# First edge stage of a two-layer graph network: exponentials and weighted values in PSUM

### Which function is being tuned?

```python
m = x[src] + edge_attr_64
seg_max = segment_max(m, dst)
ex = exp(m - seg_max[dst])
denom = segment_sum(ex, dst)
agg = segment_sum(m * (ex / denom[dst]), dst)
x = layernorm(x + relu(agg @ W0.T + b0) + x)
...
# second layer: degree-normalised weighted sum over the same edges, PReLU, residual, layernorm
```

### What does the change do?

The tiles `ex` and `mex` in SBUF go. ScalarE's second Relu and its exponential are written back into the PSUM bank `m_p` that they read, VectorE's product `m * ex` is written there too, and both sum scans read their second operand from that bank. The transposes of the chunk two later, which write the same bank, wait for the sums of the earlier chunk in place of its exponentials.

```diff
-        ex = [ca.take(COLS) for _ in range(2)]
         dec = [ca.take(COLS) for _ in range(2)]
-        mex = [ca.take(COLS) for _ in range(2)]
...
                 nc.scalar.activation(dec[u], m_p[u][:, :], ACT.Relu)
-                nc.scalar.activation(ex[u], m_p[u][:, :], ACT.Relu, scale=-1.0).then_inc(S["relu_ready"], 1)
+                nc.scalar.activation(m_p[u][:, :], m_p[u][:, :], ACT.Relu, scale=-1.0).then_inc(S["relu_ready"], 1)
                 act.wait_ge(S["relu_ready"], c + 1)
                 nc.scalar.activation(dec[u], dec[u], ACT.Exp, scale=-1.0)
-                nc.scalar.activation(ex[u], ex[u], ACT.Exp, scale=-1.0).then_inc(S["exp_ready"], 1)
+                nc.scalar.activation(m_p[u][:, :], m_p[u][:, :], ACT.Exp, scale=-1.0).then_inc(S["exp_ready"], 1)
...
-                V.tensor_tensor_scan(run_den[u][:, 1:], dec[u], ex[u], run_den[1 - u][:, COLS:], ALU.mult, ALU.add).then_inc(S["den_ready"], 1)
-                V.tensor_tensor(mex[u], m_s[u], ex[u], ALU.mult).then_inc(S["mex_ready"], 1)
+                V.tensor_tensor_scan(run_den[u][:, 1:], dec[u], m_p[u][:, :], run_den[1 - u][:, COLS:], ALU.mult, ALU.add).then_inc(S["den_ready"], 1)
+                V.tensor_tensor(m_p[u][:, :], m_s[u], m_p[u][:, :], ALU.mult).then_inc(S["mex_ready"], 1)
                 dve.wait_ge(S["mex_ready"], c + 1)
-                V.tensor_tensor_scan(run_sum[u][:, 1:], dec[u], mex[u], run_sum[1 - u][:, COLS:], ALU.mult, ALU.add).then_inc(S["sum_ready"], 1)
+                V.tensor_tensor_scan(run_sum[u][:, 1:], dec[u], m_p[u][:, :], run_sum[1 - u][:, COLS:], ALU.mult, ALU.add).then_inc(S["sum_ready"], 1)
...
                 if not first(c):
-                    pe.wait_ge(S["exp_ready"], c - 1)
+                    pe.wait_ge(S["sum_ready"], c - 1)
```

### Where does the old version spend its time?

One profiled execution on the slowest core, in us unless ns is written; L12 is line 12 of the kernel. 1 busy time (PEld: TensorE's weight loads), 2 busy tenths in 40 slices (PEclk: granted clock), 3 DMA queues, 4 the chain that ended last, 5 costly groups with the idle time before them and its releaser, 6 DMA issues.

```text
span 1720.7 us, 57801 instructions
## 1 busy us (share of the span) xinstructions
PE 1064.2 (62%) x16281; PEld 862.5 (50%) x16281; DVE 1278.6 (74%) x3957; ACT 895.2 (52%) x2769; POOL 1231.8 (72%) x1243
## 2 busy tenths in 40 slices
PE   0556778777777778965550445454445548977775
PEld 0334667666566677854440444444444548752121
DVE  2447999998989999989991445455555559968998
ACT  0187676666666643358882333333333332348885
POOL 0777777777777507877776777777777755878886
PEclk9967888888888899989995666677666679989998
DMA  1224555555545443347772444444444444324443
GB/s 56 43 55 112 123 126 122 123 123 123 123 118 121 109 117 95 101 134 256 255 253 63 105 99 107 110 103 104 107 107 103 105 97 111 100 76 141 155 152 127
DMA packets 278230, 204.70 MB, mean 119 GB/s; under 512 B 94470, under 2 KB 246461, under 8 KB 278142
## 3 DMA queue, kind: packets, MB, share of 16 engines
q1 hardware_dynamic: 238078, 167.51, 34.0%
q0 software_dynamic: 25088, 25.74, 8.7%
q10 hardware_dynamic: 14976, 10.39, 2.3%
HBM read 125.39 MB, written 77.73 MB: 118 GB/s over the span
## 4 chain that ended last, share of the span: by engine, by line
POOL 28%; DVE 26%; issue 25%; PE 8%; ACT 4%; DVEq 4%; SPq 3%; DMA 2%; POOLq 1%; ACTq 0%
POOL work L570 21%; POOL work L520 4%; PE bank L1170 4%; DVE work L1098 3%; DVE work L1054 3%; DVE work L976 2%; POOL acc L311 2%; DVEq L306 2%; DVE onehot L941 2%; DVE work L1103 2%; DVE work L1059 2%; DVE work L1113 2%; DVE onehot L920 1%; DVE work L987 1%; DVE work L977 1%
## 5 line engine op out<-in xcount | busy, mean ns | idle before, releaser
L1170 PE MATMUL bank<-steprow,onehot 128*128 128x65 bf16 (+1 forms) x14208 | 587.4, 207 | 318.8 <-DVE onehot L920 295.8
L1170 PEld LDWEIGHTS bank<-steprow,onehot 128*128 128x128 bf16 x14208 | 558.3, 107 | 348.0 <-DVE acc L311 188.6
L520 POOL DMA_INDIRECT work<-in_x,idx_now x392 | 423.0, 1079 | 168.0 <-issue 112.0
L570 POOL DMA_INDIRECT work<-hs_dram,idx_now x392 | 379.3, 968 | 123.7 <-issue 119.2
L747 ACT ACTIVATE work<-work,ewe 128x64 f32<-128x64 f32 x392 | 98.9, 335 | 310.0 <-DMA work<-hs_dram,idx_now 310.0
L311 POOL TENSOR_TENSOR acc<-acc,work 128x260 f32 (+1 forms) x208 | 168.7, 811 | 120.7 <-ACT work L686 87.1
L920 DVE TENSOR_SCALAR onehot<-node_of,rel 128x512 bf16<-128x512 bf16 x768 | 252.9, 371 | 0.0
L948 DVE TENSOR_TENSOR work<-work 128x520 f32<-128x520 f32 x98 | 67.6, 690 | 226.9 <-ACT work L623 226.8
L311 DVE TENSOR_TENSOR acc<-acc,bank 128x260 f32 (+1 forms) x384 | 161.0, 419 | 62.4 <-issue 51.7
L941 DVE TENSOR_SCALAR onehot<-node_of,rel 128x512 bf16<-128x512 bf16 x416 | 202.6, 564 | 1.8 <-PE bank L1170 1.1
L686 ACT ACTIVATE work<-bank 128x260 f32<-128x260 f32 (+1 forms) x208 | 78.2, 386 | 158.6 <-PE bank L1170 141.2
(11 more groups left out here) (198 smaller groups left out, 1842.6 us busy)
## 6 DMA issues: line engine op xcount, KB each, us to landing
steprow<-rows_dram SPq DMA_DIRECT2D x488, 97.5 KB, 2.0
rows_dram<-work SPq DMA_DIRECT2D x98, 390.0 KB, 3.6
x_dram<-work SPq DMA_DIRECT2D x49, 256.0 KB, 2.9
hs_dram<-work SPq DMA_DIRECT2D x49, 256.0 KB, 3.1
work<-x_dram SPq DMA_DIRECT2D x49, 256.0 KB, 2.8
work<-in_ef SPq DMA_DIRECT2D x97, 128.0 KB
work<-in_x SPq DMA_DIRECT2D x48, 256.0 KB, 2.9
out<-work SPq DMA_DIRECT2D x48, 256.0 KB, 2.9
```

Source lines behind the costliest of these rows:

```text
L520: nc.gpsimd.indirect_dma_start(g1[u][:, o:o + D], None, x[:, :], bass.IndirectOffsetOnAxis(ap=idx_now[u][:, n:n + 1], axis=0)).then_inc(s_ ...
L570: nc.gpsimd.indirect_dma_start(g3[u][:, n * D:(n + 1) * D], None, hs_d[:, :], bass.IndirectOffsetOnAxis(ap=idx_now[u][:, n:n + 1], axis=0) ...
L1170: last = T.matmul(u[:, q, 0:cols], onehot[:, n, t, q * P:(q + 1) * P], steprow[:, 4 * v + n, t, part, 0:cols], start=(t == 0 and part == 0 ...
```

### How fast was the old version?

| What | Value |
|---|---|
| Median of 3 runs | 1717.68 us |
| Profiled execution, own time | 1722.49 us |
| Its span | 1720.7 us |
| Busy: VectorE / GpSimd / TensorE / ScalarE | 1278.6 / 1231.8 / 1064.2 / 895.2 us |
| Chain that ended last: GpSimd / VectorE / issue / TensorE | 28% / 26% / 25% / 8% |

### What did the forecast say?

GpSimd's gathers were taken to bound the first edge stage, VectorE close behind. Of the 18.6 us that 31 chunks at 10.30 in place of 10.90 us would save, 12 us was taken, giving 1705.5 us, range 1694 to 1717.

### What happened to the run time?

The edit saved 0.7% of the run time.

The changed kernel takes 1705.64 us, the median of 6 runs (1700.2 to 1708.23), beside 1717.91 us of the kernel before in the same comparison: a ratio of 0.993, with a 95% interval of 0.9912 to 0.9948, or 12.3 us faster. The profiled execution has a span of 1706.2 us, 14.5 us under that of before.

The account below looks back on a forecast made before the run.

Parts of the forecast that it names:

- the two thirds: First edge stage: two thirds of the gathers' excess over 0.94 us goes, 0.8 us a chunk, so GpSimd could go at 10.4 us.
- the 12 us: First edge stage, 31 chunks from the 18th: VectorE's fastest turns, 10.30 us against 10.90, would save 18.6 us; 12 us taken.
- GpSimd bounds the stage, VectorE is close behind: First edge stage: gathers need 11.2 us a chunk and never wait for a free buffer; VectorE's fastest turns take 10.30 us.
- Gathers have two speeds: Gathers take 1.60 us when started inside the second sum scan with two SBUF operands, 0.94 us inside the max scan.
- VectorE's own work hardly moves: VectorE's scans in the first edge stage: each lasts 1.28 us with either kind of input.
- ScalarE has slack: ScalarE was claimed to have slack; no size given.
- The new wait of the transposes never binds: Transposes' new wait for the sums ends before their existing wait for the next chunk's max scan; no size given.
- The late sets inherit the saving: Late sets behind the first edge stage inherit what that stage saves.
- The way to slower: Gathers wait for something else, such as the SBUF decay operand, and product and scans lengthen by 0.1 us each: 1732 us.

### Why was the prediction right?

The main cause is that the gathers of the first edge stage no longer stall. Each of the two sum scans and the product on VectorE read two operands in SBUF before, and a gather that started inside one was held until the operation ended; with one operand in PSUM they hold no gather. The busy time of the 392 gathers fell from 423.0 to 387.0 us, and the stage, which the gathers had limited, ended 12.8 us earlier. The forecast was 1705.5 us and the measured median is 1705.64 us. That they agree to 0.1 us is luck, for the six runs lie between 1700.2 and 1708.2 us, and two of its steps, the two thirds and the 12 us below, were chosen and not worked out. Point by point:

- **GpSimd bounds the stage, VectorE is close behind.** Right, and shown: with half of the gathers left out, the kernel without the change took 1706.0 us and the kernel with it 1707.2 us, against 1717.7 us with all gathers and no change. With the gathers' limit lifted, the change adds nothing. More exactly, the gathers set the pace in the second half of the stage: the lead from the end of a chunk's gathers to its first sum scan fell from 33.5 us at chunk 8 to 16.2 us at chunk 32 and stayed there, while with the change it never fell under 24.7 us. From chunk 8 to 28 the two kernels run at nearly one pace, 10.60 and 10.53 us a chunk; from 28 to 48 it is 11.03 and 10.49 us, and most of the gain lies there. The prediction had the gathers as the limit of the stage without this division.
- **Gathers have two speeds, by the number of SBUF inputs of the VectorE operation in which they start.** Right, and shown by putting tiles back one at a time: with the exponentials alone in SBUF again, gathers that start inside the first scan or the product take 1.40 and 1.44 us, those inside the second scan 0.94 us; with the weighted values alone in SBUF it is the other way round, 0.94, 0.94 and 1.15 us. The Trainium skill, "SBUF — State Buffer", section "Who interferes with whom", has the rule: a VectorE instruction with two SBUF inputs contends with a GpSimd instruction that reads SBUF, one with at most one SBUF input (outside the two-port modes) doesn't. The traces agree, for gathers that read their indices from SBUF: with the exponentials back they take 1.40 to 1.44 us beside 0.94 us.
- **Two thirds of the gathers' excess over 0.94 us go, 0.8 us a chunk.** Right: 36.0 of 54.5 us, 0.73 us a chunk. The prediction's reason, that the three operations are the longest with two SBUF inputs, holds for the scans (1.28 us) and not for the product (0.66 us, where the splits into parts take 0.69 us). The trace before has the reason: 36 us of the excess lay with gathers that started in these three, 15 us of it in the product alone. Of the 18.5 us that stay, about 11 are with operations that still read two SBUF operands (the splits into parts and the quotient), and about 5 with the one-hot builds.
- **VectorE takes over, so only 12 us of the gathers' saving reach the end.** Right, with a size that was a choice between nothing and the 18.6 us of VectorE's fastest turns. From the 18th to the last chunk the pace went from 10.90 to 10.45 us, 13.8 us in all, while the gathers alone had become 36.0 us shorter; the rest became lead. That is why putting the weighted values back, which returned 6.0 us of the gathers' time, cost nothing (1704.1 us), and putting the exponentials back, which returned 25.7 us, cost 5 us (1710.7 us): there the lead was used up again, in a trace that shows 3 us of the loss within the stage.
- **VectorE's own work hardly moves.** Right for the three operations: the scans take 1.27 and 1.28 us in both kernels, the product 0.67 in place of 0.66 us. VectorE's total fell by 16.8 us in the page; its one-hot builds became shorter by 9 and 10 ns each, 10.3 us of that. It is no gain of the operands' place: with half of the gathers and the old operands VectorE's total fell by 13.3 us as well. Nor is it what made the kernel faster: with the weighted values alone back in SBUF the one-hot builds of the first edge stage took 253.4 us in all, as before the change (252.9 us; 246.4 us with it), and the whole gain stayed.
- **ScalarE has slack.** Nothing speaks against it: its total went from 895.2 to 891.7 us, and with half of the gathers left out the place of its outputs made no difference in time.
- **The new wait of the transposes never binds.** Right, and shown by the trace: at every chunk of the changed kernel the second sum scan that the transposes now wait for ends 1.36 us before the max scan that they waited for already. So the wait can't have delayed them; and with half of the gathers left out, the kernel with it and the one without it took 1707.2 and 1706.0 us.
- **The late sets inherit the saving.** Right: the last chunk is 12.8 us earlier, the median 12.3 us lower.
- **The way to slower: gathers that wait for the decay operand, and longer operations.** It didn't come: the decay still lies in SBUF and the gathers inside the three operations take 0.94 us, and none of these became longer by more than 0.01 us.

### What carries over to other kernels?

Where GpSimd's indirect gathers set the pace, look in the timeline at what VectorE runs while the slow ones start: if it is an operation with two SBUF inputs, moving one input to PSUM frees the gathers, though nothing on VectorE becomes faster. Size such a gain by the engine that comes next: here 36 us off the gathers bought 12 us, and the weighted values could have stayed in SBUF without a loss that the runs show. Leaving out half of the suspected engine's work, in the kernel before and in the changed one, tells whether a change works through that engine alone: if it does, the two take the same time, here 1706.0 and 1707.2 us.

### What did the runs show of the hardware that was not expected?

The order of the two starts decides. A gather that started at 471.08 us, 0.03 us ahead of a scan with two SBUF inputs, took its undisturbed 0.95 us, and that scan took 1.28 us as always: in the six traces none of the three scans lasts longer than 1.29 us. A gather that starts when such an operation has begun ends 0.75 us after a scan's end, or 0.81 us after the product's. One that starts in the last 0.2 us of the second scan loses nothing: before the change these took 0.94 to 0.96 us. The same page of the Trainium skill, section "🔬 SBUF: two separate sides", says that whichever starts first has the pair of SBUF ports that VectorE and GpSimd share for its whole instruction, and that the other fully blocks; these runs show that for VectorE ahead of the gather, and not for the gather ahead of VectorE, where a scan that starts 0.03 us later runs beside the gather at its full speed.

Where gathers start moves with their own length: with the weighted values alone back in SBUF, a gather came to lie 0.03 to 0.04 us ahead of the second scan in 25 of the 49 chunks, and in none before the change. By the stalls of the kernel before, 12 us were expected to return, and 6.0 us did: about 9 us in the second scan, less some 3 us that the gathers lost less elsewhere.
